# Compact correction tables, one round trip for a tile's weights, and earlier expert loads in a two-layer attention and feed-forward kernel

### Which function is being tuned?

```
def L0_xattn(query, key, value, Wq, bq, Wk, bk, Wv, bv, Wo, bo, rel_k_table, rel_v_table):
    H, D_K, MAX_REL = 16, 16, 16
    dist = r[None, :] - r[:, None]
    ids = jnp.clip(dist, -MAX_REL, MAX_REL) + MAX_REL      # 33 relative positions
    rel_k, rel_v = rel_k_table[ids], rel_v_table[ids]
    q, k, v = proj(query, Wq, bq), proj(key, Wk, bk), proj(value, Wv, bv)
    logits = einsum('bhqd,bhkd->bhqk', q, k) + einsum('bhqd,qkd->bhqk', q, rel_k)
    w = softmax(logits)
    x = einsum('bhqk,bhkd->bhqd', w, v) + einsum('bhqk,qkd->bhqd', w, rel_v)
    return merge_heads(x) @ Wo.T + bo

x = x + L0_xattn(layernorm(x), ctx, ctx, ...)
x = x + L0_ffn(layernorm(x))         # one of 4 experts for each token, gelu, layernorm
x = x + L1_xattn(layernorm(x), ctx, ctx, mask, ...)
x = x + L1_ffn(layernorm(x))         # ternary weights
```

### What was edited?

The tables bd, mx, dv and mxv are loaded in compact form and spread over the heads on VectorE and GpSimd; key weights `wk0` come without their zero padding and are padded by GpSimd; the masks of the constants come at one column for 16 queries or keys, and the constants in one load. The value bias goes into a row of `mxv`. Key weights and context are loaded from ScalarE's queue. A tile's weights are written to DRAM in four transfers for both halves together and read back in one, after all eight of its pairs. Experts 0 to 2 and the first late weights are loaded as soon as tile 0's `rel` is there, expert 3 (whose memory holds the setup) behind the setup's users. ORDER is rearranged, and 12 instead of 9 warm-up products run.

```diff
-WARM_UP = 9
+WARM_UP = 12
...
 SETUP_PACKS = {
-    "q": dict(wq0=C * D, bq=C),
-    "b": dict(bd_plus=D, bd_minus=D),
-    "k": dict(wk0=C * G * P, bk=G),
-    "m": dict(mx_plus=2 * P, mx_minus=2 * P),
-    "w": dict(wv0=C * D, vrow_a=D, vrow_b=D),
-    "r": dict(dv_plus=3 * P, dv_minus=3 * P, mxv_plus=2 * P, mxv_minus=2 * P),
+    "q": dict(wq0=C * D, bq=C, bk=G, relk=2 * R, relk_first=1, clip_first=ROWS, clip_last=ROWS, of_head=H8),
+    "r": dict(dv_plus=3 * DK, dv_minus=DK, of_head_v=H8, mxv_plus=G * DK, mxv_minus=G * DK, mxv_sign=1, of_head_x=G * H8),
 }
+KEY_PACK = dict(wk0=C * D)
+KEY_PAD = C * G * P
 CONTEXT_PACKS = {
     "c": dict(ctxT=C * S),
+    "w": dict(wv0=C * D),
     "v": dict(wk1=C * D, wv1=C * D),
 }
...
-CONSTS = dict(ident=P, mask_q=S, step_k=S, step_v=T * STEPS, tail_mask=JB - BAND, parity=2, firsts=E)
+BLOCKS = S // R
+CONSTS = dict(ident=P, mask_q=BLOCKS, step_k=BLOCKS + 1, step_v=T * STEPS, tail_mask=JB - BAND, parity=2, firsts=E)
...
 ORDER_TABLE = """
-    keys1 0
-    scores 0
+    values0 0
+    scores 0, keys1 0
     scores 1
-    scores 2, values0 0
-    scores 3
-    scores 4, probs_T 0
-    scores 5, sums 0, probs_T 1
+    scores 2
+    scores 3, probs_T 0
+    scores 4
+    scores 5, probs_T 1
     scores 6
-    scores 7
-    scores 8, probs_T 2, probs_T 3
+    scores 7, probs_T 2, probs_T 3
+    scores 8, sums 0
     scores 9
-    scores 10, values1 0, inverse 0, sums 1
-    scores 11, probs_T 4, probs_T 5
-    scores 12
-    scores 13
-    scores 14, weigh 0, unload 0, probs_T 6, probs_T 7
-    scores 15, inverse 1, probs_T 8, weigh 1, probs_T 9, band_T 0, sums 2, probs_T 10, sums 3
-    unload 1, probs_T 11, rel_v 0, inverse 2, probs_T 12, out0 0, ffn_stats 0, probs_T 13, probs_T 14
-    weigh 2, probs_T 15, ffn_in 0, band_T 1, unload 2, router 0, unload 3, weigh 3, inverse 3
-    experts 0, rel_v 1, gelu 0, up 0, out0 1, up 1, up 2, ffn_stats 1, up 3
-    ffn_in 1, up 4, up 5, router 1, up 6, experts 1, up 7, down 0, ffn_out 0
-    down 1, gelu 1, l1_stats 0, up 8, gelu 2, up 9, up 10, b1 0, l1_in 0
-    up 11, up 12, l1_q 0, up 13
+    scores 10
+    scores 11, inverse 0
+    scores 12, probs_T 4, sums 1
+    scores 13, probs_T 5, weigh 0
+    scores 14
+    scores 15, probs_T 6, probs_T 7, values1 0, inverse 1, unload 0, probs_T 8, weigh 1, band_T 0
+    probs_T 9, sums 2, probs_T 10, sums 3, unload 1, rel_v 0, probs_T 11, out0 0, ffn_stats 0
+    inverse 2, unload 2, weigh 2, probs_T 12, ffn_in 0, probs_T 13, router 0, probs_T 14, probs_T 15
+    b1 0, experts 0, weigh 3, inverse 3, up 0, band_T 1, unload 3, up 1, rel_v 1
+    up 2, out0 1, up 3, ffn_stats 1, up 4, ffn_in 1, up 5, router 1, up 6
+    up 7, experts 1, down 0, down 1, up 8, gelu 0, gelu 1, up 9, ffn_out 0
+    up 10, l1_stats 0, l1_in 0, up 11, l1_q 0, up 12, gelu 2
     scores 16
...
+        for mem, packs_there, at in ((w1_mem, SETUP_PACKS, (E - 1) * C * I), (wf_mem, CONTEXT_PACKS, 0)):
...
+        wk0_mem = w1_mem[:, (E - 1) * C * I + C * I - KEY_PAD:]
...
+        bd, mx_clip, mx_cut = Y[:, 0, :], Y[:, 1, :], X2[:, 0, 0:ROWS]
+        wk0_plain = FN
+        pack_at["k"] = wk0_plain[:, :, :].rearrange("p c d -> p (c d)")
...
             def load_pack(n):
                 sp.dma_start(pack_at[n], packs[n]).then_inc(pack_loaded[n], 16)
             sp.dma_start(X[:, 0, :], tile(x, 0)).then_inc(x_loaded[0], 16)
-            sp.dma_start(ident, consts[:, 0:P]).then_inc(ident_loaded, 16)
-            for n in ("q", "b"):
-                load_pack(n)
+            sp.dma_start(const_mem[:, :], consts).then_inc(const_loaded, 16)
+            load_pack("q")
...
             sp.wait_ge(v1_zeroed, 1)
             zero_scratch(0)
-            for n in ("c", "k", "m"):
-                load_pack(n)
-            sp.dma_start(const_mem[:, P:], consts[:, P:]).then_inc(const_loaded, 16)
+            load_pack("w")
             zero_scratch(1)
-            for n in ("w", "v", "r"):
+            for n in ("r", "v"):
                 load_pack(n)
...
             for step, u in ORDER:
-                if step == "unload" and u < 2 * T:
-
-                    t, half = u // 2, u % 2
-
-                    def band_back(half):
-                        sp.wait_ge(w_written[t], 16 * RG * (half + 1))
-                        sp.dma_start(band[:, t, half, :, :].rearrange("p j h -> p (j h)"),
-                                     bass.AP(w_scr[t].tensor, half * SCR * H8, [[(WIN + 1) * H8, P], [1, JB * H8]])).then_inc(band_loaded[t], 16)
-                    if half == 1:
-                        band_back(0)
-                    sp.wait_ge(exped, RG * (u + 1))
+                if step == "unload" and u < 2 * T and u % 2 == 1:
+
+                    t = u // 2
+                    sp.wait_ge(exped, PAIRS * (t + 1))
                     for g, queries, keys in windows(t, MARGIN - key0[t]):
-                        sp.dma_start(window(w_scr[t], g, half, 1), probs0[t][queries, half:half + 1, keys, :].rearrange("p o k h -> p o (k h)")).then_inc(w_written[t], 16)
-                    if half == 1:
-                        band_back(1)
+                        sp.dma_start(window(w_scr[t], g), probs0[t][queries, :, keys, :].rearrange("p o k h -> p o (k h)")).then_inc(w_written[t], 16)
+                    sp.wait_ge(w_written[t], 16 * RG)
+                    sp.dma_start(band[:, t, :, :, :].rearrange("p o j h -> p o (j h)"), skewed(w_scr[t])).then_inc(band_loaded[t], 16)
...
             pool.wait_ge(xn_ready, T)
+            pool.wait_ge(pack_loaded["k"], 16)
+            pool.wait_ge(wk0_zeroed, 1)
+            Gp.tensor_copy(wk0_mem.rearrange("p (n d) -> p n d", d=ROWS)[:, :, 0:DK], wk0_plain[:, :, :].rearrange("p c (h d) -> p (c h) d", d=DK)).then_inc(wk0_padded, 1)
+            pool.wait_ge(const_loaded, 16)
+            Gp.tensor_copy(step_mem[:, :].rearrange("p (m i) -> p m i", i=R), step_blocks.unsqueeze(2).broadcast_to([P, BLOCKS + 1, R])).then_inc(steps_spread, 1)
             Gp.memset(rel0[:, :, :, :], 0.0).then_inc(zeros_made, 1)
             Gp.memset(rel1[:, :, :, :], 0.0).then_inc(zeros_made, 1)
...
             pool.wait_ge(pack_loaded["r"], 16)
-            Gp.tensor_tensor(dv[:, :, :].rearrange("p a b -> p (a b)"), setup("dv_plus"), setup("dv_minus"), ALU.subtract).then_inc(pool_consts, 1)
-            Gp.tensor_tensor(mxv[:, :, :].rearrange("p a b -> p (a b)"), setup("mxv_plus"), setup("mxv_minus"), ALU.subtract).then_inc(pool_consts, 1)
+            dv_cut = setup("dv_plus").rearrange("p (j d) -> p j d", j=3)
+            Gp.tensor_tensor(dv_cut, dv_cut, setup("dv_minus").unsqueeze(1).broadcast_to([P, 3, DK]), ALU.subtract).then_inc(tables_cut, 1)
+            Gp.tensor_scalar(setup("mxv_minus"), setup("mxv_minus"), setup("mxv_sign"), None, ALU.mult).then_inc(tables_cut, 1)
+            pool.wait_ge(tables_cut, 2)
+            Gp.tensor_tensor(setup("mxv_plus"), setup("mxv_plus"), setup("mxv_minus"), ALU.add).then_inc(tables_cut, 1)
+            pool.wait_ge(tables_cut, 3)
+            Gp.tensor_tensor(dv[:, :, :].rearrange("p j (h d) -> p j h d", h=H8), dv_cut.unsqueeze(2).broadcast_to([P, 3, H8, DK]),
+                             setup("of_head_v").unsqueeze(1).unsqueeze(3).broadcast_to([P, 3, H8, DK]), ALU.mult).then_inc(pool_consts, 1)
+            Gp.tensor_tensor(mxv[:, :, :].rearrange("p g (h d) -> p g h d", h=H8), setup("mxv_plus").rearrange("p (g d) -> p g d", g=G).unsqueeze(2).broadcast_to([P, G, H8, DK]),
+                             setup("of_head_x").rearrange("p (g h) -> p g h", g=G).unsqueeze(3).broadcast_to([P, G, H8, DK]), ALU.mult).then_inc(pool_consts, 1)
             pool.wait_ge(rel_loaded[0], 16 * RG)
-            load_expert(3)
-            pool.wait_ge(v0_ready, 1)
-            pool.wait_ge(k0_ready[1], 2 * RG)
-            pool.wait_ge(pool_consts, 2)
-            for e in range(3):
+            for e in range(E - 1):
                 load_expert(e)
             pool.dma_start(late_mem[:, 0:LATE_FIRST], late[:, 0:LATE_FIRST]).then_inc(late_loaded[0], 16)
             pool.dma_start(rows[:, 0, :], rows_in[0:D].partition_broadcast(P)).then_inc(rows_loaded[0], 16)
-            pool.wait_ge(ident_loaded, 16)
-            pool.wait_ge(const_loaded, 16)
+            pool.wait_ge(k0_ready[0], RG)
+            pool.wait_ge(k0_ready[1], 2 * RG)
+            pool.wait_ge(q0_ready, 2)
+            pool.wait_ge(pool_consts, 2)
+            load_expert(E - 1)
             Gp.tensor_copy(v0[:, :, :, DK:ROWS], step_v.unsqueeze(2).broadcast_to([P, T, H, STEPS])).then_inc(steps_ready, 1)
...
-            pool.wait_ge(band_loaded[0], 16 * C)
+            pool.wait_ge(band_loaded[0], 16)
+            pool.wait_ge(v0_psum, 1)
             pool.wait_ge(k1_psum, 1)
             pool.wait_ge(v1_psum, 1)
             pool.dma_start(wf, wf_in.rearrange("(i p) d -> p i d", p=P)).then_inc(wf_loaded, 16)
...
             act.dma_start(X[:, 1, :], tile(x, 1)).then_inc(x_loaded[1], 16)
+            for n in ("k", "c"):
```

(163 more changed lines are left out.)

16 lines of the change are left out of this document (7 added, 9 removed).

### What did one profiled run look like?

How to read it: one execution, slowest core, us unless ns; L and a number is a source line. 1 busy time by engine, 2 the same in 40 slices (tenths; PEclk the granted TensorE clock), 3 DMA queues, 4 the chain that set the end, 5 groups by cost and what they waited for, 6 DMA issues and landing times.

```text
span 156.0 us, 2845 instructions; the slowest of 8 cores (149.3 to 156.0 us)
## 1 busy us (share of the span) xinstructions
PE 129.6 (83%) x994; PEld 113.2 (73%) x994; DVE 84.0 (54%) x327; ACT 63.1 (40%) x183; POOL 37.2 (24%) x51
## 2 busy tenths in 40 slices
PE   7698988499999459930999999999999998998811
PEld 7396776388886358810899999999999876896400
DVE  6622830799999264530363203161080289878793
ACT  3122281489999412120500020100518649689400
POOL 6599340259000067040000210013000013000110
PEclk9999999869999956996599999999999999999996
DMA  4999968779999138972000000000000000000001
GB/s 107 223 266 326 309 136 178 165 230 279 319 323 260 54 126 201 250 286 58 3 0 6 2 0 0 4 0 0 0 4 0 0 0 0 4 4 0 4 0 67
DMA packets 7898, 16.35 MB, mean 105 GB/s; under 512 B 1772, under 2 KB 3948, under 8 KB 7884
## 3 DMA queue, kind: packets, MB, share of 16 engines
q1 hardware_dynamic: 5420, 8.30, 19.9%
q0 software_dynamic: 1776, 6.95, 15.3%
q10 hardware_dynamic: 688, 0.92, 1.6%
HBM read 13.01 MB, written 2.87 MB: 102 GB/s over the span
## 4 chain that ended last, share of the span: by engine, by line
PE 34%; DMA 33%; DVE 10%; SPq 9%; issue 7%; ACT 6%; POOL 0%; DVEq 0%; ACTq 0%
PE PS L838 23%; DMA w_scr<-w 9%; DMA w_scr<-rel 8%; DMA const_mem<-in_consts 6%; SPq L414 5%; PE PS L1030 4%; DMA e_scr<-band 4%; ACT rel L563 4%; DMA rel<-e_scr 3%; DVE sm L685 2%; PE PS L966 2%; PE PS L916 2%; DMA band<-w_scr 1%; SPq L370 1%; PE PS L983 1%
## 5 line engine op out<-in xcount | busy, mean ns | idle before, releaser
L563 ACT ACTIVATE rel<-sm,mx 128x256 f32<-128x256 f32 (+1 forms) x48 | 24.7, 557 | 9.2 <-DVE mx L685 8.8
L441 POOL TENSOR_TENSOR rs<-rs,minus_half 128x1 f32<-128x1 f32 x10 | 5.9, 594 | 75.0 <-DVE rs L616 74.8
L916 PE MATMUL PS<-k,q 128*128 128x256 f32 x64 | 16.7, 404 | 2.9 <-DVE mx L685 2.9
L685 DVE CUSTOM_DVE_ANT_0 sm<-PS,rel 128x256 f32<-128x256 f32 x32 | 17.9, 612 | 0.0
L916 PEld LDWEIGHTS PS<-k,q 128*128 128x128 f32 x64 | 12.3, 204 | 5.2 <-DVE mx L685 3.3
L838 PE MATMUL PS<-w,w_mem 128*128 128x128 f32 x128 | 15.7, 278 | 0.0
L838 PE MATMUL PS<-rel,w_mem 128*128 128x128 f32 x128 | 15.6, 278 | 0.0
L838 PEld LDWEIGHTS PS<-rel,w_mem 128*128 128x128 f32 x128 | 14.9, 192 | 0.3
L838 PEld LDWEIGHTS PS<-w,w_mem 128*128 128x128 f32 x128 | 14.9, 192 | 0.2
L594 ACT ACTIVATE w<-PS 128x512 f32<-128x512 f32 x4 | 2.4, 597 | 30.8 <-PE PS L838 30.8
L946 PE MATMUL PS<-const_mem,rel 128*128 128x128 f32 x80 | 13.2, 295 | 1.8 <-ACT rel L563 1.1
(11 more groups left out here) (160 smaller groups left out, 228.5 us busy)
## 6 DMA issues: line engine op xcount, KB each, us to landing
w_mem<-in_w POOLq DMA_DIRECT2D x4, 1024.0 KB, 11.2
rel<-e_scr SPq DMA_DIRECT2D x8, 158.0 KB, 4.4
wf_mem<-in_wf POOLq DMA_DIRECT2D x1, 1024.0 KB, 9.4
e_scr<-band ACTq DMA_DIRECT2D x2, 384.0 KB, 5.7
band<-w_scr SPq DMA_DIRECT2D x4, 192.0 KB, 4.5
late_mem<-in_late POOLq DMA_DIRECT2D x1, 768.0 KB, 13.6
w_mem<-in_pack_r SPq DMA_DIRECT2D x1, 640.0 KB, 12.7
w_scr<-w SPq DMA_DIRECT2D x8, 79.0 KB, 6.9
```

What stands on the lines that cost most here:

```text
L441: Gp.tensor_tensor(rs[:, n:n + 1], rs[:, n:n + 1], minus_half[:, :], ALU.pow).then_inc(rs_ready, 1)
L563: ins = A.activation(dst, sm[:, n % S_RING, i, 0:nk], ACT.Exp, bias=mx[:, a, h:h + 1], scale=-1.0, accum_out=sums[:, a, h:h + 1])
L685: ins = V.tensor_tensor_reduce(out=sm[:, n % S_RING, i, 0:nk], in0=bank(n % S_RING)[:, i * S:i * S + nk], in1=added, scale=1.0, scalar=3.0 ...
L916: ins = TE.matmul(bank(n % S_RING)[:, i * S:i * S + nk], q, k, start=True, stop=True)
```

### How fast was the old version?

| | before |
|---|---|
| time, median of 2 runs | 157.42 us (156.76 to 158.07) |
| time of the profiled execution | 157.76 us |
| its span, first to last instruction of the slowest core | 156.0 us (cores: 149.3 to 156.0) |
| busy: TensorE, VectorE, ScalarE, GpSimd | 129.6, 84.0, 63.1, 37.2 us |
| mean granted clock of TensorE on that core | 0.937 of full speed |
| moved by DMA | 16.35 MB |
| share of the chain that ended last: TensorE, DMA, VectorE | 34%, 33%, 10% |

### Faster or slower?

Change in run time: -4.7%.

The kernel after takes 149.62 us (median of 11 runs, 148.03 to 151.08) where the kernel before took 157.66 us beside it. The ratio is 0.953, with a 95% interval of 0.941 to 0.965; ratios here leave out runs in which one die took longer at a lower granted clock, so they differ a little from those of the medians. The time fell by 8.0 us.

The account below looks back on a forecast made before the run. The prediction took two round trips through DRAM to set the order. From 157.4 us it took 4.5 for earlier first scores and 9 for idle time, and added 0.5 for spreading: 144.4 us, between 138.5 and 151.

Parts of the forecast that it names:

- About 9 us from the idle stretches around the second band: Mid-kernel, 52 to 60 and 66 to 74 us: expert work while tile 1's band travels takes back about 9 of 10.7 us idle.
- About 4.5 us from compact tables in the setup: Ahead of tile 0's first scores: constants landing before the band copy and less traffic move them forward by about 4.5 us.
- the 3 us forecast for them: Tile 0's band write and read through DRAM: with less traffic, estimated 3 us less than the 12 us they take.
- The tail is unchanged work: End of the kernel: the work there stays the same, so the sum has no term for it.
- 0.5 us for GpSimd's spreading: Beside the transfer waits: extra spreading on GpSimd costs perhaps 0.5 us.
- The strongest case for slower: Late whole-tile writes meet expert loads, 10.46 us each, and padding delays zeroed buffers: about 160 us; chance of slower 0.03.

### Why the prediction came out as it did

The main cause of the 8.0 us is the new order of the steps. With that table alone, and all loads, tables and transfers written as before, the kernel took 148.69 us against 156.50 (ratio 0.950), as much as the whole change (0.953). In the old order TensorE and VectorE reached the step that needs tile 1's band before tile 0's router; on the slowest core the band came back at 73.8 us, TensorE stood idle for 6.25 us, and the router was read at 76.6 us (on the other seven cores VectorE waited 1.3 to 4.2 us for the band). In the new order router and first expert products go ahead, the router is read at 66.9 us, and the band, taken up at 70.2 us, holds nobody. Putting that one step back ahead of the router in the kernel after took nearly all away (154.97 us against 155.96, ratio 0.993).

The step is not the whole of it. Moved alone in the kernel before, it gave no clear gain (156.48 us against 155.96, runs from 152.59 to 157.58): on four of the eight cores the first expert product then came late, on the slowest after 2.5 us of waiting for the experts' bias, which stood behind the same band on its queue. With the bias early too the ratio was 0.989; with the seven lines between the two attentions rewritten it was 0.965 (0.949 to 0.980). What the rest of the table adds is not separated: it also starts the loads of three experts some 5 us earlier, as the values that they wait for come first in it.

The prediction, step by step:

- *About 9 us from the idle stretches around the second band.* On the slowest cores TensorE's idle time there fell by 8.7 us, and expert work does run while tile 1's band travels, as forecast. But the reasons put beside it were fewer transfers for the weights and earlier loads, and the order was not named. Fewer transfers did not bring it about: with a tile's weights in two halves again the kernel kept its gain (149.32 us, ratio 0.954), and with the new order alone the second band was still back only at 70 us. Nor did the seven lines need earlier expert loads (31.8 us there, 32.8 in the kernel before). That the size came so close is partly luck. It was read from the slowest core, where the wait was longest; on the mean of the eight cores 6.4 us lay idle in the two stretches, and 4.9 of them went. And some of the idle time moved: 3.9 us appeared between 36 and 44 us, where tile 1's first scores waited for a read that shared the DMA engines with the early experts.
- *About 4.5 us from compact tables in the setup.* This is the term that was mis-sized: 2.6 us at the first score (28.2 to 25.6 us on the slowest cores), and nothing of it at the first expert product, which came at 67.2 us on the mean of the cores with the compact tables and at 67.4 us with the new order alone. The band's two hops gave back more than the 3 us forecast for them (8.3 us from its write to the first score, 13.6 before; no run had the compact tables alone). But the query pack landed at 10.5 us, not 7.9, since key weights and context were now loaded beside it, and the prediction left that out. After 3.4 us of idle the granted clock of TensorE was 0.50, the 1.2 GHz level, and the 16 products on that pack took 3.78 us. With those two loads put behind the pack, it landed at 7.4 us, the products took 2.05 us at a clock of 1.00, and the time fell to 144.36 us (ratio 0.927).
- *What the first score gained was lost again* ahead of the first expert product. On the four cores whose idle time between 36 and 44 us was over 3 us, that product came at 68.3 to 70.2 us, on the other four at 62.6 to 66.9. Holding the experts until tile 1's read was done removed this stop, and the time stayed (148.80 us, ratio 0.959): tile 0's weights could be read back at 49.9 us, hardly earlier than without the hold (50.2), and tile 0's correction now waited 4.1 us for them. The likely reason is the 4 MB of experts among the small transfers that the chain needs; no run had that stretch without them.
- *The tail is unchanged work.* Not quite: from the first expert product to the end it took 77.9 us instead of 75.1. The products of tile 1's correction moved behind that product; no run priced them by themselves.
- *0.5 us for GpSimd's spreading.* It padded and spread in 1.0 us, and its zeroing of the first buffer was done at 13.2 us, ahead of the first read into it at 19.9. It was not on the path; no run priced it by itself.

So the forecast of 144.4 us was too low by 5.2 us, within its range; the setup term is the step that failed. The strongest case for slower, late whole-tile writes under the expert loads, did come about in part: on the slowest core the two writes took 11.7 and 11.3 us until their bands could be read back. It cost no more, as in the new order the second write has work beside it; with the experts held it took 4.2 us, and the time stayed.

The Trainium skill, "DMA: Bandwidth & Descriptors", section "Issuing engines are not separate DMA queues", says that transfers started by the scalar, sync and GpSimd engines run on the same 16 DMA engines and interleave. The traces agree: the query pack took 8.8 us from issue to landing beside two loads of another queue and 5.8 us ahead of them. The Trainium skill, "TensorE: Matmul & The Clock Gate", section "What's actually happening", gives the idle level of the clock as half of 2.4 GHz; the trace agrees with 0.50 after the idle time.

### What carries over to other kernels?

Where every engine follows one fixed order, look for the step that waits for a transfer and ask what stands behind it that does not need it; moving that work ahead was worth 5% here, and the smaller tables and merged transfers added nothing to it as they were loaded. A single moved step may only show the next wait: follow it (here the bias on the same queue, then the work between the products) before you judge the order. Put the load that the first product needs ahead of the others, not beside them: here that took the ratio from 0.953 to 0.927.

### What did the runs show of the hardware that was not expected?

Where the load is issued counted for more than its bytes: at 311.5 KB against 257 KB before, the query pack took 8.8 us beside key weights and context, 5.8 us with the same two loads queued behind it, and 6.2 us in the kernel before. And on the slowest cores a late load was paid twice: 3.1 us in landing and 1.7 us more in the 16 products behind it, at half the clock. Landing early is not all that these products need: in the kernel before, with 9 warm-up products instead of 12, they began at 7.0 to 7.9 us and took 2.02 to 3.68 us over the cores.
